# Five call orders of a decoder-layer kernel made anew

## The edit

Each engine's `step(i)` has its calls in another order; no function that they call is changed. Where a call is moved over the edge of the list, its letter is changed with it (`values(g, 1)` at step i is `values(j, 1)` at step i + 1), so much of the diff for PE and ACT is a turn of the list, by which the same calls stand in nearly the same succession. The whole diff:

```diff
--- before.py
+++ after.py
@@ -639,17 +639,17 @@
 
             def step(i):
                 f, g, j, k, l = i + 1, i - 1, i - 2, i - 3, i - 4
-                load_w13(f)
                 load_stack(f, 0)
                 write_maxima(i)
-                later_inputs(i)
-                load_info(j, 0)
+                write_parts(f, 1)
                 load_infoT(g)
-                write_parts(f, 1)
                 load_stack(f, 1)
-                blank_tails(l)
                 load_info(j, 1)
+                load_w13(f + 1)
+                later_inputs(f)
                 write_parts(f + 1, 0)
+                load_info(g, 0)
+                blank_tails(l - 1)
 
             for i in STEPS:
                 step(i)
@@ -981,6 +981,23 @@
 
             def step(i):
                 f, g, j, k, l = i + 1, i - 1, i - 2, i - 3, i - 4
+                query_key(g)
+                scores(g, 6)
+                cross_transposes(l, 2, 0)
+                gate_logits(g)
+                scores(g, 7)
+                values(j, 1)
+                scores(g, 8)
+                cross_scores(l, 3)
+                scores(g, 9)
+                cross_transposes(l, 2, 1)
+                xn2_T(g)
+                cross_values(l, 1)
+                scores(g, 10)
+                cross_query(k)
+                cross_values(l, 2)
+                cross_transposes(l, 3, 0)
+                scores(g, 11)
                 values(j, 2)
                 ranks(g)
                 cross_scores(k, 0)
@@ -994,8 +1011,8 @@
                 out_T(j, 1)
                 scores(i, 1)
                 cross_scores(k, 1)
+                value_heads(i)
                 cross_transposes(k, 0, 1)
-                value_heads(i)
                 scores(i, 2)
                 cross_values(k, 0)
                 value_sums(i)
@@ -1005,27 +1022,10 @@
                 scores(i, 4)
                 cross_scores(k, 2)
                 on_T(i)
+                scores(i, 5)
                 cross_transposes(k, 1, 1)
-                scores(i, 5)
                 out_proj(j)
                 values(g, 0)
-                query_key(i)
-                scores(i, 6)
-                values(g, 1)
-                scores(i, 7)
-                gate_logits(i)
-                cross_transposes(k, 2, 0)
-                scores(i, 8)
-                cross_scores(k, 3)
-                scores(i, 9)
-                cross_transposes(k, 2, 1)
-                xn2_T(i)
-                cross_values(k, 1)
-                cross_query(j)
-                scores(i, 10)
-                cross_values(k, 2)
-                cross_transposes(k, 3, 0)
-                scores(i, 11)
 
             for i in STEPS:
                 step(i)
@@ -1194,49 +1194,49 @@
 
             def step(i):
                 f, g, j, k, l = i + 1, i - 1, i - 2, i - 3, i - 4
+                info_high(k, 1)
+                cross_copy(l, 3, 0)
+                maxima_exp(g)
+                p_exp(j, 11)
+                maxima_T(g)
+                cross_copy(l, 3, 1)
+                weights_hi(i)
+                cross_exp(k, 0)
+                p_exp(g, 0)
+                normalised1(f)
+                cross_copy(k, 0, 0)
+                p_exp(g, 1)
+                cross_copy(k, 0, 1)
                 p_exp(g, 2)
                 cross_exp(k, 1)
                 normalised3(l)
                 value_sums(i)
                 p_exp(g, 3)
-                weights_hi(i)
+                cross_copy(k, 1, 0)
                 norms_T(i)
-                cross_copy(k, 1, 0)
                 p_exp(g, 4)
                 on_T(j)
-                info_high(j, 0)
+                p_exp(g, 5)
                 cross_copy(k, 1, 1)
-                p_exp(g, 5)
                 cross_exp(k, 2)
                 query_key(f)
                 p_exp(g, 6)
                 split_cast(f, 0)
+                gate_logits(l)
                 p_exp(g, 7)
-                gate_logits(l)
-                split_cast(f, 1)
+                info_high(j, 0)
                 p_exp(g, 8)
                 cross_copy(k, 2, 0)
                 normalised2(j)
-                p_exp(g, 9)
+                split_cast(f, 1)
                 gate_exp(l)
                 xn2_T(j)
-                info_high(j, 1)
+                p_exp(g, 9)
                 cross_copy(k, 2, 1)
+                p_exp(g, 10)
                 cross_exp(k, 3)
                 scales(k)
                 cross_query(j)
-                p_exp(g, 10)
-                p_exp(g, 11)
-                cross_copy(k, 3, 0)
-                maxima_T(i)
-                cross_copy(k, 3, 1)
-                cross_exp(j, 0)
-                p_exp(i, 0)
-                normalised1(f + 1)
-                cross_copy(j, 0, 0)
-                p_exp(i, 1)
-                maxima_exp(i)
-                cross_copy(j, 0, 1)
 
             for i in STEPS:
                 step(i)
@@ -1453,17 +1453,17 @@
 
             def step(i):
                 f, g, j, k, l = i + 1, i - 1, i - 2, i - 3, i - 4
+                alpha_max(i, 5)
                 self_add(j)
-                alpha_max(i, 5)
                 statistics2(j)
                 alpha_max(i, 6)
                 alpha_max(i, 7)
+                gate_shift(l)
+                alpha_max(i, 8)
                 heads_out(g, 0)
-                alpha_max(i, 8)
-                gate_shift(l)
                 cross_max(k, 3)
+                cross_min(k)
                 alpha_max(i, 9)
-                cross_min(k)
                 choices(l)
                 alpha_max(i, 10)
                 query_low(j)
@@ -1479,13 +1479,13 @@
                 head_sums(g, 1)
                 alpha_max(f, 1)
                 statistics3(k)
+                value_heads(f)
                 cross_max(j, 1)
-                value_heads(f)
+                head_rec(g)
                 alpha_max(f, 2)
-                head_rec(g)
                 alpha_max(f, 3)
+                statistics1(f + 2)
                 alpha_max(f, 4)
-                statistics1(f + 2)
                 cross_max(j, 2)
 
             for i in STEPS:
@@ -1650,35 +1650,35 @@
 
             def step(i):
                 f, g, j, k, l = i + 1, i - 1, i - 2, i - 3, i - 4
-                row_inputs(l - 1)
-                masked(j, 10)
                 cross_weight(l)
-                info_low(k, 1)
-                masked(j, 11)
-                residual(j)
                 send_rows(l - 1)
+                blank_stacks(f)
+                deviation3(l)
                 masked_sums(g)
-                deviation3(l)
+                normal_heads(j)
                 masked(g, 0)
                 masked(g, 1)
-                normal_heads(j)
                 masked(g, 2)
-                weights_lo(i)
                 masked(g, 3)
                 masked(g, 4)
-                deviation1(f + 1)
-                blank_stacks(f + 1)
                 masked(g, 5)
+                weights_lo(i)
+                row_inputs(l)
                 deviation2(j)
+                masked(g, 6)
                 split_rest(f, 0)
-                masked(g, 6)
+                masked(g, 7)
+                info_low(j, 0)
                 split_rest(f, 1)
-                masked(g, 7)
-                masked(g, 8)
-                info_low(j, 0)
                 cross_diff(k)
                 cross_den(k)
+                masked(g, 8)
                 masked(g, 9)
+                masked(g, 10)
+                masked(g, 11)
+                deviation1(f + 1)
+                residual(g)
+                info_low(j, 1)
 
             for i in STEPS:
                 step(i)
```

## What the kernel has to compute

```python
x = x + self_attention(layernorm(x), Wqkv, bqkv, Wr, br)   # 16 heads, 256 rows a batch
xn = layernorm(x)
q = xn @ W.T + b
x = x + softmax(q @ ctx.T) @ ctx                            # 1601 context rows a batch
xn = layernorm(x)
scores = softmax(xn @ gate_w.T)                             # 8 experts
_, indices = top_k(scores + gate_bias, 2)
y = sum over e of mlp_e(xn) * combine[:, e]                 # silu(x @ w1.T) * (x @ w3.T) @ w2.T
x = x + y + mlp_shared(xn)
```

## Baseline

| what | value |
|---|---|
| median of 3 runs | 820.75 us |
| the profiled execution's own time | 816.5 us |
| its span | 814.5 us |
| granted TensorE clock, mean | 0.945 |
| busy: PE, PEld, DVE, ACT, POOL | 80%, 61%, 58%, 56%, 57% |
| chain that ended last, by engine | PE 50%, DVE 21%, issue 11%, POOL 4%, DMA 4%, ACT 4% |

### One profiled run, no edit

How to read it: one execution, slowest core, us unless ns; L and a number is a source line. 1 busy time by engine, 2 the same in 40 slices (tenths; PEclk the granted TensorE clock), 3 DMA queues, 4 the chain that set the end, 5 groups by cost and what they waited for, 6 DMA issues and landing times.

```text
span 814.5 us, 17148 instructions
## 1 busy us (share of the span) xinstructions
PE 651.5 (80%) x5461; PEld 493.9 (61%) x5504; DVE 469.3 (58%) x1197; ACT 458.5 (56%) x1054; POOL 464.0 (57%) x780
## 2 busy tenths in 40 slices
PE   1546789988889888798887988889871988899885
PEld 0223456666666666676665766666760777678774
DVE  0424657778677686777867768675644332222227
ACT  3133666856758667485775856657641345555441
POOL 5222835767667677676766856666534325555560
PEclk9965899999999999999999999999996799999998
DMA  2363354451443414434244351431214212222119
GB/s 64 80 155 86 74 175 101 114 143 46 127 131 82 131 46 127 134 73 136 44 130 128 83 133 42 131 96 50 69 32 101 57 41 74 73 68 68 52 38 295
DMA packets 65109, 77.94 MB, mean 96 GB/s; under 512 B 9314, under 2 KB 50679, under 8 KB 64896
## 3 DMA queue, kind: packets, MB, share of 16 engines
q1 hardware_dynamic: 60672, 68.39, 32.2%
q0 software_dynamic: 4352, 8.47, 3.0%
HBM read 54.30 MB, written 22.64 MB: 94 GB/s over the span
## 4 chain that ended last, share of the span: by engine, by line
PE 50%; DVE 21%; issue 11%; POOL 4%; DMA 4%; ACT 4%; another core or an unknown queue 3%; SPq 3%; POOLq 0%; ACTq 0%; DVEq 0%
PE banks L720 6%; PE banks L978 5%; PE banks L292 4%; PE banks L940 4%; DVE mx L1295 4%; PE banks L960 4%; PE banks L760 3%; PE banks L730 3%; PE banks L314 3%; PE banks L243 3%; DMA k_stack<-parts 2%; POOL sorted_rows L1638 2%; DVE xmin L1332 2%; DVE xmax L1326 2%
## 5 line engine op out<-in xcount | busy, mean ns | idle before, releaser
L1193 ACT ACTIVATE prob<-banks 128x512 f32<-128x512 f32 x192 | 115.5, 602 | 100.5 <-PE banks L723 65.6
L720 PE MATMUL banks<-kst,qst 48*128 48x128 bf16 (+1 forms) x512 | 78.4, 255 | 70.6 <-DMA qst<-q_parts 24.2
L1295 DVE TENSOR_REDUCE mx<-banks 128x2 f32<-128x512 f32 x128 | 88.0, 688 | 39.1 <-PE banks L730 35.8
L978 PE MATMUL banks<-info,xprobT 128*128 128x128 f32 (+1 forms) x832 | 105.2, 277 | 2.5 <-issue 1.4
L1613 POOL TENSOR_SCALAR_AFFINE_SELECT prob<-prob 128x256 f32<-128x256 f32 (+1 forms) x192 | 91.6, 486 | 20.9 <-ACT prob L1193 20.8
L978 PEld LDWEIGHTS banks<-info,xprobT 128*128 128x128 f32 (+1 forms) x832 | 98.2, 192 | 6.2 <-ACT xprobT L1084 2.6
L720 PEld LDWEIGHTS banks<-kst,qst 48*128 48x128 bf16 x512 | 29.6, 96 | 114.0 <-issue 35.1
L1291 DVE TENSOR_REDUCE mx<-banks 128x4 f32<-128x512 f32 x64 | 44.1, 689 | 94.5 <-remote 59.2
L1638 POOL DMA_INDIRECT sorted_rows<-row,place x64 | 64.9, 1014 | 49.3 <-DVE place L1452 34.7
L723 PE MATMUL banks<-qst,kst 51*128 51x128 bf16 (+1 forms) x512 | 78.1, 255 | 1.6 <-ACT prob L1193 1.1
L1084 ACT COPY xprobT<-banks 128x512 f32<-128x512 f32 (+2 forms) x128 | 64.8, 506 | 21.9 <-PE banks L960 17.2
(11 more groups left out here) (185 smaller groups left out, 1623.8 us busy)
## 6 DMA issues: line engine op xcount, KB each, us to landing
infoT<-in_ctxT SPq DMA_DIRECT2D x16, 800.5 KB
info<-in_ctx SPq DMA_DIRECT2D x16, 448.0 KB
kst<-k_stack SPq DMA_DIRECT2D x32, 192.0 KB
info<-in_ctx SPq DMA_DIRECT2D x16, 320.0 KB
q_parts<-parts SPq DMA_DIRECT2D x32, 96.0 KB, 3.0
k_stack<-parts SPq DMA_DIRECT2D x32, 96.0 KB, 3.0
qst<-q_parts SPq DMA_DIRECT2D x32, 96.0 KB
infoT<-sorted_rows SPq DMA_DIRECT2D x36, 65.0 KB
```

What stands on the lines that cost most here:

```text
L720: pe.matmul(alpha_bank[:, c * w:(c + 1) * w], lhsT=q[:, h, qs], rhs=k[:, h, keys], start=(c == 0), stop=False, skip_group_check=True)
L978: mm = pe.matmul(ps[:, V_BANK, u * P:(u + 1) * P], lhsT=xprobT[hf][0:w, m - blocks[0], :], rhs=info[0:w, m, :], start=(m == blocks[0]), st ...
L1193: act.activation(prob[n % 2][:, kind * 512:(kind + 1) * 512], ps[:, G_BANK, :], ACT.Exp, scale=SCALE).then_inc(s["p_exp"], 1)
L1295: dve.tensor_reduce(mx[:, 1, h:h + 2], bank.rearrange("p (c n) -> p c n", c=2), AX.X, ALU.max).then_inc(s["alpha_max"], 1)
```

## Expected

It took a chain of waits, through PE for most of a step and then DVE, as the bound. Filling DVE's hole, 16 steps x 0.31 us = 5 us off 820.75 us, gave 816 us, range 800 to 832 us.

## Measured

The edit saved 4.8% of the run time.

The kernel after the change takes 782.9 us (median, 776.85 to 790.81) against 822.64 us before, measured again beside it. The ratio is 0.952, with a 95% interval of 0.948 to 0.956: faster by nearly 5%, some 40 us. Every ratio here is taken over the executions in the quicker of two states that the core shows, so it can differ by up to 0.003 from the quotient of two medians.

What follows compares the result with a forecast made beforehand.

Steps and rivals of the forecast that it cites:

- All DVE work up to the last maximum stays the same, so the chain's DVE part keeps its length.: DVE's stretch of each loop step, about 324 to 336 us: same work up to the last maximum, so no change in length.
- the minimum's "1.45 us": On DVE in each step: the minimum's 1.45 us come before unit 9's maximum instead of behind it, where DVE has work anyway.
- The sum is 16 steps x 0.31 us.: DVE's 0.31 us wait for PE before an addition, filled by a ready maximum in each of 16 steps: 5 us off.
- the routing drain keeps its loop: On ACT: the routing drain keeps its loop, while the weights' copy goes where ACT had idled for 3 us.
- I expect them to fit: Context rows asked for before the stack's pieces fit the about 7 us before the maxima; otherwise 24 us more, 840 us.

## Review

### Why the prediction was wrong

The prediction said 816 us, with 800 to 832 us as the range; the kernel took 782.9 us. The main cause of the gain is the new order of POOL's calls. Put alone into the kernel before, it took the time from 822.1 to 800.0 us. With the other four orders new and only POOL's put back, the kernel took 825.6 us, so nothing was gained. The orders of PE, ACT and DVE add the rest once POOL's is there: with all but SP's order new the kernel took 777.0 us.

- "All DVE work up to the last maximum stays the same, so the chain's DVE part keeps its length." This is the step that failed. The calls are the same, their lengths aren't. DVE was busy for 469.3 us before and 432.9 us after, and its share of the chain fell from 21% to 6%. Before, POOL's subtraction for the low part of the context (2.1 us and 1.3 us a batch) and its bias addition (0.7 us) ran beside DVE's tiny operations on the path, which waited for them: a minimum over two columns 1.25 us in the mean instead of 0.23 us, the negation of the maxima 0.51 instead of 0.18 us, the difference that splits them 0.59 instead of 0.19 us.
- The prediction moved the minimum's "1.45 us" about as a fixed price, and the number itself was the clue: 1.45 us for 2 columns, while a neighbour needs 0.68 us for 512. It spoke of ACT's, DVE's and SP's lists, but priced nothing of POOL's, which had 4% of the chain before. There lay the cause: in the kernel after the new list puts the 1.3 us subtraction and the addition behind the splitting of the maxima, and the 2.1 us subtraction ahead of the minimum.
- How much of the gain is this hold is not settled by one run. Making only the minimum free of it gave 822.0 us, no change, since the hold passed to the next operations. Replacing POOL's subtractions by fills of the same length cut DVE's busy time by 14.7 us and the kernel still took 820.4 us, as PE's clock fell to half for 3.4 us or more in each of the seven steps in the middle of the loop. The one such step of before in which the clock fell like that took 35.3 us, six of the seven with fills 34.0 to 34.3 us, so the subtractions' hold is worth about 1.2 us of the 2.3 us a step. With POOL's list alone DVE's busy time fell by 21.3 us and the time by 22 us, but that the one makes the other is not shown: with POOL's and SP's lists new, DVE's busy time fell by 22.6 us, the step only from 33.7 to 33.3 us, and the kernel took 810.0 us. What is shown is that POOL's list does it, and that a short step needs the free DVE operations and a second thing, which comes next.
- This second thing acts at the head of a step. A step works through 12 units of scores, each with an exponential on ACT. With POOL's list alone, the product that turns the maxima round started 1.66 us behind the start of their negation instead of 2.48 us: 0.8 us, from DVE's shorter operations. The first unit's exponential came 5.3 us behind the negation instead of 8.3 us. The other 2.2 us are a delay with which PE's results reach ACT and DVE while POOL starts its four scattered transfers. Moved to a later place alone, these transfers took the delay with them and the kernel took 826.7 us, no gain. In the new order the first unit gets through ahead of the delay; the second is hit by it, so that some 2 us of the 3 us stay (its exponential at 8.4 instead of 10.3 us). With SP's list new too the second was hit harder, at 10.1 us, and with that nearly all of the step's gain was gone. That the 0.8 us let the first unit slip past is read from the times, not tried by itself.
- "The sum is 16 steps x 0.31 us." The hole of 0.31 us before the addition did go, but it was a small part of 2.3 us a step. In the profiled executions, 31.7 us apart, the seven middle steps took 222.0 us instead of 237.7 us, 15.8 us less. The stretch up to the seventh batch gave about 10 us and the end of the loop 7 us, the latter although the prediction had "the routing drain keeps its loop"; behind the loop 0.7 us were lost. Both gains are missing with POOL's list alone (232.6 us up to the seventh batch against 232.2 us before, 157.1 us at the end against 155.4 us). With the orders of POOL, PE and ACT new, the first stretch took 225.8 us at the mean granted clock that it had before, 0.90, so some 6 of the 10 us come with PE's and ACT's orders; after the change it took 222.5 us at 0.95, so the clock may have given the rest. The end of the loop took 154.5 us in that kernel and 146.8 us with DVE's order new too (148.6 us after the change), so its gain comes only with DVE's. Which calls bring these gains was not tried.
- "I expect them to fit", of the context rows ahead of the stack. This held for the change as a whole. PE did wait for the stack in the middle steps after, up to 2.17 us, and with SP's order put back the step took 31.1 instead of 31.4 us; yet the whole kernel showed no difference beyond its interval (0.954, 0.944 to 0.964, against 0.952). Beside POOL's list alone SP's new order was not harmless: the step took 33.3 instead of 31.4 us.

### What to carry to other kernels

Before keeping an operation's length in a sum over a new order, ask whether its size explains it: here VectorE's operations over 2 to 32 columns took 0.14 to 0.23 us when free and up to 1.45 us when held, and the timeline of GpSimd beside them showed by what. An engine with 4% of the chain can still set the chain's length through the operations that it holds up, and freeing one held operation only can pass the hold to the next, so move the holder. A fall in an engine's busy time is no proof that it made the time shorter: look for a run in which the one fell and the other didn't. When a saving doesn't show in the time, compare the granted clock of the same stretch first.

### What the runs showed that was not expected

- While GpSimd starts its four scattered transfers of 128 rows, the results of TensorE reach ScalarE and VectorE late: 2.39 us from the last matmul to the exponential, against 0.27 us with the transfers elsewhere, and the delay follows the transfers when they are moved (2.16 us at their new place). No run here shows why.
- The clock can take a saving back. With GpSimd's subtractions replaced by fills the clock was at its lower level, 1.2 GHz, in at least 3.40 us of each middle step (0.51 instead of 1.00), after a stretch in which PE had been busy for 6.21 of 9.06 us, against 6.26 of 9.07 us in a step before the change in which it stayed at 2.4 GHz.
- A reduction with one input took 0.14 us beside GpSimd's 2.1 us subtraction, where the same minimum with two inputs had taken 1.25 us in the mean.
